# Mixture-of-experts stage: last batch's routing moved to VectorE, a fifth buffer of rows, rows asked for ahead of weights

**Profile.** One profiled execution on the slowest core, in us unless ns is written; L12 is line 12 of the kernel. 1 busy time (PEld: TensorE's weight loads), 2 busy tenths in 40 slices (PEclk: granted clock), 3 DMA queues, 4 the chain that ended last, 5 costly groups with the idle time before them and its releaser, 6 DMA issues. The chain is left out here.

```text
span 1155.6 us, 22679 instructions
## 1 busy us (share of the span) xinstructions
PE 1016.4 (88%) x6632; PEld 419.9 (36%) x6636; DVE 941.6 (81%) x2158; ACT 785.2 (68%) x1717; POOL 668.6 (58%) x1250
## 2 busy tenths in 40 slices
PE   5899978999999999998989889998898888899892
PEld 4676742223222222222322222222232222666671
DVE  7777755899999889898898988989889981479774
ACT  1466630398888878888788887888878787334340
POOL 6733332322675756757566675666756445777875
PEclk9999998899999999999999999999999999999996
DMA  6100004523514335142351423514234005457650
GB/s 157 32 1 0 0 25 86 111 57 57 111 47 86 89 63 111 44 89 82 69 112 38 95 78 74 110 35 99 76 76 107 25 18 178 118 181 213 179 163 23
DMA packets 101753, 95.74 MB, mean 83 GB/s; under 512 B 20029, under 2 KB 92926, under 8 KB 101640
## 3 DMA queue, kind: packets, MB, share of 16 engines
q1 hardware_dynamic: 95032, 81.48, 30.2%
q0 software_dynamic: 5312, 12.73, 3.1%
q10 hardware_dynamic: 1296, 0.20, 0.1%
HBM read 50.82 MB, written 42.52 MB: 81 GB/s over the span
## 5 line engine op out<-in xcount | busy, mean ns | idle before, releaser
L1540 DVE TENSOR_REDUCE a_mx<-ps_x 128x1 f32<-128x512 f32 x1024 | 638.1, 683 | 58.8 <-PE ps_x L1024 53.9
L1129 ACT ACTIVATE a_prob<-ps_s 128x512 f32<-128x512 f32 x1024 | 543.1, 604 | 84.2 <-PE ps_s L1031 76.1
L1024 PE MATMUL ps_x<-ks,a_qs 48*128 48x512 bf16 x1024 | 329.9, 386 | 56.8 <-DVE a_mx L1540 50.6
L1031 PE MATMUL ps_s<-a_qs,ks 50*128 50x512 bf16 x1024 | 328.3, 385 | 8.7 <-ACT a_prob L1129 8.2
L1046 PE MATMUL ps_o<-a_prob,vaug 128*32 128x512 f32 x2048 | 273.6, 606 | 0.0
L1024 PEld LDWEIGHTS ps_x<-ks,a_qs 48*128 48x128 bf16 x1024 | 73.7, 93 | 363.0 <-DVE a_mx L1540 285.9
L1820 ACT ACTIVATE vg_t<-ps_s,x_tok 128x512 f32<-128x512 f32 (+1 forms) x60 | 36.3, 634 | 85.6 <-issue 55.4
L1709 POOL DMA_INDIRECT out<-vaug,e_ids x70 | 77.1, 1101 | 19.5 <-issue 19.5
L1031 PEld LDWEIGHTS ps_s<-a_qs,ks 50*128 50x128 bf16 x1024 | 72.6, 93 | 41.8 <-ACT a_prob L1129 36.8
L1300 POOL TENSOR_TENSOR x_tok<-x_tok,a_vg_tok 128x512 f32<-128x512 f32 x15 | 19.5, 1301 | 109.6 <-ACT a_vg_tok L1134 109.6
L1293 POOL DMA_INDIRECT rows<-a_row,a_pos_i x64 | 65.1, 1017 | 28.5 <-issue 15.5
(11 more groups left out here) (289 smaller groups left out, 1616.8 us busy)
## 6 DMA issues: line engine op xcount, KB each, us to landing
stacks<-a_parts SPq DMA_DIRECT2D x192, 128.0 KB, 2.4
a_qs<-stacks SPq DMA_DIRECT2D x64, 192.0 KB, 4.6
ks<-stacks SPq DMA_DIRECT2D x64, 192.0 KB, 5.0
x_tok<-rows SPq DMA_DIRECT2D x15, 520.0 KB
rows<-vg_t SPq DMA_DIRECT2D x7, 520.0 KB
a_qk<-in_L_ffn_W SPq DMA_DIRECT2D x14, 256.0 KB
a_z<-in_L_ffn_W SPq DMA_DIRECT2D x7, 256.0 KB
a_z_t<-in_L_ffn_W SPq DMA_DIRECT2D x7, 256.0 KB
```

The lines of the kernel that those rows point to most:

```text
L1024: pe.matmul(ps_x[:, bank(b, n), :], qs[b % 2][own, pair, qt * P:(qt + 1) * P], ks[b % 2][own, pair, :], start=True, stop=True).then_inc(mx ...
L1031: pe.matmul(ps_s[:, bank(i, n), :], ks[r][own, pair, kt * P:(kt + 1) * P], qs[r][own, pair, :], start=True, stop=True).then_inc(qk_mm, 1)
L1129: act.activation(prob[:, (s // 2) % RING, u % 4, :], ps_s[:, bank(i, u), :], ACT.Exp, scale=SCALE).then_inc(exp_done, EXP_STEP)
L1540: dve.tensor_reduce(mx[:, half, col:col + 1], ps_x[:, bank(b, n), :], AX.X, ALU.max)\
```

**Timings so far.**

| what | us |
|---|---|
| time, median of 3 runs | 1156.46 (1155.78 to 1157.24) |
| the profiled execution, its own time | 1157.35 |
| its span in the trace | 1155.6 |
| TensorE busy | 1016.4 (88%) |
| VectorE busy | 941.6 (81%) |
| ScalarE busy | 785.2 (68%) |
| GpSimd busy | 668.6 (58%) |
| TensorE, VectorE, GpSimd busy, 950 to 1000 | 45.59, 9.43, 33.14 |
| TensorE, VectorE, GpSimd busy, 1000 to 1050 | 42.25, 38.60, 37.83 |
| TensorE, VectorE, GpSimd busy, 1050 to 1100 | 46.10, 41.42, 38.33 |
| TensorE, VectorE, GpSimd busy, 1100 to 1156 | 31.46, 34.14, 33.55 |

**Computes.**

```python
x = _layer_norm(src + attn, ln1_g, ln1_b)
keys = (x @ router_w + router_b)[..., 0]
expert_idx = jnp.remainder(jnp.floor(keys).astype(jnp.int32), N_EXPERTS)
for e in range(N_EXPERTS):
    h = jax.nn.relu(x @ W1[e] + b1[e])          # 128 -> 512
    y = h @ W2[e] + b2[e]                       # 512 -> 128
    ff_out = ff_out + jnp.where((expert_idx == e)[..., None], y, 0.0)
return _layer_norm(x + ff_out, ln2_g, ln2_b)    # and the caller adds its own x
```

**Modification.** For the last sequence, the norm, the router's key and the choice of expert are computed by VectorE (`last_rows`) in place of GpSimd; GpSimd keeps one step of it (the power for the inverse standard deviation). TensorE does block 1 ahead of the last "rk" matmuls and block 2 behind them (before: both ahead), and VectorE does block 1 behind the last ranks; GpSimd's order of sends and inverse deviations at the start of the stage is changed to suit. The second norm's beta is added to the residual when the row is made, by GpSimd, so that one addition (line 1994) leaves VectorE's work on each block. The rows get a fifth buffer. SyncE's load is split in two, and it asks for the rows of block j ahead of the weights of block j - 1. Hunks that only add a semaphore, a third row of `route_i`, or the condition `i < B` around GpSimd's share of the last sequence are left out, in part.

```diff
             sp.wait_ge(scattered, 16 * T * (B - 2))
-            for j in range(ex.EARLY):
-                if j == 2:
-                    ex.sp_pad_behind(sp)
-                    sp.wait_ge(pv_mm, (B - 1) * (SLOTS // 2))
+            for j in range(2):
+                ex.sp_rows(sp, j)
+                ex.sp_weights(sp, j)
+            ex.sp_pad_behind(sp)
+            sp.wait_ge(pv_mm, (B - 1) * (SLOTS // 2))
+            ex.sp_rows(sp, 2)
+            for j in range(3, ex.NB):
                 if j == ex.EARLY - 1:
                     sp.wait_ge(scattered, 16 * T * B)
                     ex.sp_pad_ends(sp)
-                ex.sp_load(sp, j)
-            sp.wait_ge(ex.table_done, 3)
-            sp.wait_ge(ex.padded, 16 * (2 * E - 1))
-            for j in range(ex.EARLY, ex.NB):
+                if j == ex.EARLY:
+                    sp.wait_ge(ex.table_done, 3)
+                    sp.wait_ge(ex.padded, 16 * (2 * E - 1))
                 if ex.tiles[j] < ex.T:
                     sp.wait_ge(ex.table_done, 4)
-                ex.sp_load(sp, j)
+                ex.sp_rows(sp, j)
+                ex.sp_weights(sp, j - 1)
+            ex.sp_weights(sp, ex.NB - 1)
...
             ex.pe_layer2(pe, 0)
             ex.pe_block(pe, 1)
-            ex.pe_block(pe, 2)
             body(B + 1, (B + 1) % 2)
-            for j in range(3, ex.NB):
+            for j in range(2, ex.NB):
...
+                    if i < B:
+                        wait(pool, stat2_done, T * i)
+                        passed()
...
-                    pool.tensor_copy(row[:, :, D:2 * D], x_tok[:, tokens(i - 1), :]).then_inc(res_done, 1)
+                    pool.tensor_tensor(row[:, :, D:2 * D], x_tok[:, tokens(i - 1), :], bcast_rows(ex.ln_gb[:, 1, :]), ALU.add)\
+                        .then_inc(res_done, 1)
...
-                    if i == B:
-                        ex.pool_rstd(pool, 0)
...
             steps(nc.gpsimd, body, B)
-            ex.pool_block(pool, 1)
-            ex.pool_rstd(pool, 2)
+            ex.pool_rstd(pool, 0)
             find_places(B - 1)
             send_rows(B - 1, range(0, T // 2))
-            ex.pool_out(pool, 1)
-            ex.pool_rstd(pool, 3)
+            ex.pool_rstd(pool, 1)
             send_rows(B - 1, range(T // 2, T))
+            for j in (2, 3):
+                ex.pool_out(pool, j - 2)
+                ex.pool_rstd(pool, j)
             ex.pool_out(pool, 2)
             for j in range(4, ex.NB):
...
+            def last_rows():
+
+
+                dve.wait_ge(stat2_done, T * B)
+                for t in range(T):
+                    dve.bn_aggr(mean_var[:, t, :], stats2[:, t, :]).then_inc(last_step, 1)
+                dve.wait_ge(last_step, T)
+                dve.tensor_scalar(vareps2[:], mean_var[:, :, 1], EPS, None, ALU.add).then_inc(mean2_step, MEAN_STEPS)
+                dve.wait_ge(key_step, 9 * (B - 1))
+                dve.wait_ge(hot_done, B - 1)
+                dve.wait_ge(pos_done, B - 1)
+                dve.wait_ge(rstd2_done, B)
+                for t in range(T):
+                    dve.tensor_scalar(tnorm[:, t, :], r_in[:, t, :], mean_var[:, t, 0:1], rstd2[:, t:t + 1],
+                                      ALU.subtract, ALU.mult).then_inc(tnorm_done, 1)
+                dve.wait_ge(tnorm_done, T * B)
+                dve.tensor_tensor(tnorm[:], tnorm[:], bcast_rows(ln_g), ALU.mult).then_inc(x2_step, 1)
+                dve.wait_ge(x2_step, 2 * B - 1)
+                dve.wait_ge(scattered, 16 * T * (B - 1))
+                dve.sem_inc(ex.dve_passed, 1)
+                dve.tensor_tensor(row[:, :, 0:D], tnorm[:], bcast_rows(ln_b), ALU.add).then_inc(x2_step, 1)
+                dve.wait_ge(x2_step, 2 * B)
+                dve.tensor_tensor(tnorm[:], row[:, :, 0:D], bcast_rows(rw), ALU.mult).then_inc(key_step, 1)
+                dve.wait_ge(key_step, 9 * (B - 1) + 1)
+                dve.tensor_reduce(route[:, 0, :], tnorm[:], AX.X, ALU.add).then_inc(key_step, 7)
+                dve.wait_ge(key_step, 9 * (B - 1) + 8)
+                dve.tensor_scalar(route[:, 1, :], route[:, 0, :], router_b[:, 0:1], None, ALU.add).then_inc(key_step, 1)
+                dve.wait_ge(key_step, 9 * B)
+                dve.tensor_copy(route_i[:, 0, :], route[:, 1, :]).then_inc(last_step, 1)
+                dve.wait_ge(last_step, T + 1)
+                dve.tensor_tensor(route[:, 2, :], route_i[:, 0, :], route[:, 1, :], ALU.is_gt).then_inc(last_step, 1)
+                dve.wait_ge(last_step, T + 2)
+                dve.tensor_tensor(route_i[:, 1, :], route_i[:, 0, :], route[:, 2, :], ALU.subtract).then_inc(last_step, 1)
+                dve.wait_ge(last_step, T + 3)
+                dve.tensor_scalar(route_i[:, 2, :], route_i[:, 1, :], E - 1, None, ALU.bitwise_and).then_inc(last_step, 1)
+                dve.wait_ge(last_step, T + 4)
+                dve.tensor_tensor(hot[:, T:2 * T, :], route_i[:, 2, :].rearrange("p (t a) -> p t a", a=1)
+                                  .broadcast_to([P, T, E]), e_iota[:], ALU.is_equal).then_inc(hot_done, 1)
...
                     if i == B and s == ROUTE // 2:
+                        last_rows()
                         ex.dve_block(dve, 0)
...
-            ex.dve_block(dve, 1)
             body(B + 1, (B + 1) % 2)
             dve.wait_ge(misc_free, used(B + 1, "rk"))
             ex.dve_counts(dve)
-            ex.dve_block(dve, 2, ex.dve_late_filled)
-            ex.dve_block(dve, 3, ex.dve_late_pairs)
-            ex.dve_block(dve, 4, ex.dve_late_experts)
-            ex.dve_block(dve, 5, ex.dve_late_rows)
-            ex.dve_block(dve, 6, ex.dve_half_counts)
-            ex.dve_block(dve, 7, ex.dve_half_table)
-            for j in range(8, ex.NB):
+            ex.dve_block(dve, 1, ex.dve_late_filled)
+            ex.dve_block(dve, 2, ex.dve_late_pairs)
+            ex.dve_block(dve, 3, ex.dve_late_experts)
+            ex.dve_block(dve, 4, ex.dve_late_rows)
+            ex.dve_block(dve, 5, ex.dve_half_counts)
+            ex.dve_block(dve, 6, ex.dve_half_table)
+            for j in range(7, ex.NB):
                 ex.dve_block(dve, j)
...
-        self.ROWS = ROWS = 4
+        self.ROWS = ROWS = 5
...
+        self.rows.append(part(values, at + T * D + wide, wide).rearrange("p (t w) -> p t w", t=T))
...
-    def sp_load(self, sp, j):
-        io, E, block_w = self.io, self.E, self.block_w
-        at, w, r, tiles = slice(self.entry[j], self.entry[j] + 1), j % self.RING, j % self.ROWS, self.tiles[j]
+    def sp_weights(self, sp, j):
+        io, E = self.io, self.E
+        at, w = slice(self.entry[j], self.entry[j] + 1), j % self.RING
         e = sp.value_load(self.table[0:1, 0, at], min_val=0, max_val=E - 1)
         one = bass.ds(e, 1)
         if j >= self.RING:
@@ -1735,6 +1784,10 @@
         sp.dma_start(self.w1[w], io.W1[one].rearrange("a p f -> p (a f)")).then_inc(self.weights_in[w], 16)
         sp.dma_start(self.w2[w], io.W2[one].rearrange("a (f p) d -> p (a f) d", p=P)).then_inc(self.weights_in[w], 16)
         sp.dma_start(self.biases[w], self.biases_all[:, one, :].rearrange("p a n -> p (a n)")).then_inc(self.weights_in[w], 16)
+
+    def sp_rows(self, sp, j):
+        E, block_w = self.E, self.block_w
+        at, r, tiles = slice(self.entry[j], self.entry[j] + 1), j % self.ROWS, self.tiles[j]
         start = sp.value_load(self.table[0:1, 1, at], min_val=0, max_val=E * self.seg + (E - 2) * block_w)
         if j >= self.ROWS:
             sp.wait_ge(self.result_done, j + 1 - self.ROWS)
@@ -1990,9 +2043,7 @@
                               ALU.subtract, ALU.mult).then_inc(self.tn_done, 1)
         dve.wait_ge(self.tn_done, done + T)
         dve.tensor_tensor(tn, tn, self.bcast(self.ln_gb[:, 0, :], T), ALU.mult).then_inc(self.affine, 1)
-        dve.wait_ge(self.affine, 2 * j + 1)
-        dve.tensor_tensor(tn, tn, self.bcast(self.ln_gb[:, 1, :], T), ALU.add).then_inc(self.affine, 1)
-        dve.wait_ge(self.affine, 2 * j + 2)
+        dve.wait_ge(self.affine, j + 1)
         dve.tensor_tensor(self.result[r][:, 0:T], tn, rows[:, :, D:2 * D], ALU.add).then_inc(self.result_done, 1)
```

More of the change, by code:

```diff
@@ L749, in attention_program @@
         route = sb("route", [P, 8, T])
-        route_i = sb("route_i", [P, 2, T], I32)
+        route_i = sb("route_i", [P, 3, T], I32)
         apart = sb("apart", [P, T, E])
@@ L806, in attention_program @@
         key_step = sem("key_step")
+        last_step = sem("last_step")
         res_done = sem("res_done")
@@ L1339, in body @@
                 if on(i, -1):
-                    wait(pool, stat2_done, T * i)
-                    passed()
-                    mean_and_variance(stats2, mean2_step, MEAN_STEPS * (i - 1), shift2[:], -1.0, vareps2[:])
+                    if i < B:
+                        wait(pool, stat2_done, T * i)
+                        passed()
+                        mean_and_variance(stats2, mean2_step, MEAN_STEPS * (i - 1), shift2[:], -1.0, vareps2[:])
```

(15 more changed lines are left out.)

**After the run.** Change in run time: +0.31%.

| kernel | time, us |
|---|---|
| before, median of 26 runs | 1156.76 (1154.63 to 1159.28) |
| changed, median of 26 runs | 1160.07 (1155.76 to 1165.54) |
| ratio | 1.0031 (95% interval 1.0021 to 1.004) |
| profiled execution of the changed kernel, its own time and span | 1160.82, 1159.1 |

The change made the kernel slower by 3.3 us, where 13.5 us less had been forecast. These are the lines of the timeline of TensorE in the changed kernel that answer to the earlier trace rows: start, duration, line, tiles.

A forecast was written before the change was run, and what follows sets the result against it. TensorE alone would be 16.6 us earlier, with GpSimd nearest its limit from about 1000 on; 16.6 + 1, less about 4 held back by GpSimd and VectorE, is 13.5 us: 1143 us expected, range 1136 to 1150.

The forecast's parts named there:

- Beta on VectorE: Expert blocks: the beta addition leaving VectorE, about 0.7 us a block, is hidden behind TensorE except some 1 us in the tail.
- the fifth buffer: Later expert blocks: a buffer comes free too late, largest stop 2.79 us; a fifth removes stops of about 4.6 us.
- The wait for the one-hot tile: Expert stage: TensorE's 4.86 us wait and slowed matmuls, 6.9 us, go as VectorE finishes the tile about 14 us sooner.
- The last scatter: Blocks 4 to 8: 34.9 us where 29.8 are needed; block 8's rows wait for it; doing it earlier removes 5.1 us.
- The tail: End of the expert stage: the only place where taking the beta addition off VectorE shows, some 1 us gained.
- The 4 us that the prediction took off: Expert stage: about 4 us of the gain held back by GpSimd and by VectorE's later start on block 0.
- Sends getting longer: GpSimd's sends, crowded by row and weight loads: 0.2 us more for each of 74 gives 1158 us; slower had chance 0.03.

**Why the prediction was wrong.**

**The main cause.** The forecast was 13.5 us less; the changed kernel took 1160.07 us for 1156.76, 3.3 more. It is slower because the addition of beta, moved from VectorE's expert blocks to GpSimd, stands in the attention pipeline of every sequence ahead of the subtraction (the split of q and k into parts) that ScalarE waits for. It takes 1.27 us where the copy took 0.61. The attention is 16.65 us longer for it (expert block 0 starts at 997.11 instead of 980.46), and this outweighs 13.8 us gained behind it. With the same addition on the same engine, put behind the choice of experts, the kernel took 1142.37 us, beside 1155.79 for the kernel before. With nothing but that addition moved in the kernel before, the attention was 16.9 us longer; with the copy put back in the changed kernel, expert block 0 started at 977.74; with a second, useless copy of 0.61 us at that place, the kernel before took 1167.93 instead of 1155.79 us.

**How 0.66 us become 1.3 us a sequence.** VectorE's first operation on the ranks marks the sequences. From 12 intervals the mean is 48.23 us before and 49.56 after. Three marks of each, before and changed:

```profile
799.30 0.16 DVE L1505 TENSOR_TENSOR a_place<-ps_m,count 128x16 f32<-128x16 f32 x1
...
847.80 0.17 DVE L1505 TENSOR_TENSOR a_place<-ps_m,count 128x16 f32<-128x16 f32 x1
...
896.04 0.16 DVE L1505 TENSOR_TENSOR a_place<-ps_m,count 128x16 f32<-128x16 f32 x1
```
```profile
813.55 0.17 DVE L1553 TENSOR_TENSOR a_place<-ps_m,count 128x16 f32<-128x16 f32 x1
...
863.77 0.17 DVE L1553 TENSOR_TENSOR a_place<-ps_m,count 128x16 f32<-128x16 f32 x1
...
912.68 0.16 DVE L1553 TENSOR_TENSOR a_place<-ps_m,count 128x16 f32<-128x16 f32 x1
```

Of the 12, the five in which the granted clock stayed at 2.4 GHz are 0.4 to 0.7 us longer than the same ones before, 0.55 in the mean: about the addition's own time. The seven in which it fell to 1.2 GHz are 1.6 to 2.1 us longer, 1.9 in the mean. 5 x 0.55 + 7 x 1.9 is 16.1, and the 12 are 15.9 us longer together, of the 16.65. A stop of TensorE of 0.89 to 1.19 us, waiting for ScalarE, ended less than 2 us ahead of each fall. The same stop stands in the other five (0.89 or 0.90 us), without a fall. The Trainium skill, "TensorE: Matmul & The Clock Gate", Part 1, describes a gate that sets the array's clock by how busy the array has been. The trace agrees with that in part: no fall in the kernel before, where TensorE was busy for 3.36 us of the four around the first stop, and seven in the changed one, where it was 2.69. But 2.70 us of four stand ahead of stops without a fall too, so the busy time does not tell the two kinds apart. Over the runs the falls go with the loss: seven with 16.65 us, six with 16.9 (beta alone moved; one of them lasted about twice as long), two with 9.0 (the second copy), and none where the copy was back or the addition came later. That the longer stop brings the falls on is read from this and from the order of events; what picks the sequences stays open, and no run held the clock.

**The step that failed.** The prediction treated beta as something that leaves VectorE, and left out what it adds: GpSimd's copy of the residual becomes an addition in all 16 sequences, all through the attention, ahead of the stretch that the prediction looked at. The step left out is the term for the attention: it stands at nothing in the sum, without a reason, and measured 16.65 us. The diff showed the line, and the profile of the kernel before had both durations, by groups from 320 to 940:

```profile
L1382 POOL TENSOR_TENSOR a_row<-a_tnorm,rows_b 128x512 f32<-128x512 f32 x13 | 16.5, 1271 | 0.0
...
L1356 POOL COPY a_row<-x_tok 128x512 f32<-128x512 f32 x13 | 8.0, 612 | 0.0
```

Two inputs of that size take GpSimd 1.27 us, the copy 0.61 us. Even so, 16 x 0.66 is only 10.6 us; the falls of the clock would not have been in that sum. The Trainium skill, "GPSIMD Engine Reference", section 3.1, explains the difference by the read port that two inputs share; the two durations agree in direction with it. GpSimd was busy for only 58% of the span of the kernel before. It is idle for 5.7 us a sequence in one piece, but behind the choice of experts, waiting for ScalarE, and not at this place.

**Beta on VectorE, said to be hidden behind TensorE but for 1 us in the tail, and the fifth buffer, put at 4.6 us.** Wrong: beta is worth 8 us in the expert stage (161.6 us with it back on VectorE, 153.6 in the changed kernel, 153.4 with the addition late). VectorE's loop over a full block takes 7.45 us with it and 6.72 without, and TensorE's 7.45. The late rows were read as a lack of buffers; for the most part they were late because VectorE's results were. From block 8 to block 19 it is 75.1 us before and 69.3 in the changed kernel. With beta alone moved, four buffers and the old order of loads (the weights of a block ahead of its rows), it is 68.7. With the fifth buffer but beta back on VectorE it is 74.7 in the new order and 72.7 in the old. So beta brings most of this gain, and the fifth buffer 0.4 to 2.4 us. With beta back, TensorE still waited 9.1 us for weights when rows were asked for ahead of weights, and 6.7 us ahead of its transposes in the old order, for a stage of 161.6 and 161.7 us.

**The wait for the one-hot tile, 6.9 us.** Right: 7.0. From block 1 to block 4 it took 22.5 us instead of 29.5. VectorE needs 8.5 us from the statistics to the tile (1003.74 to 1012.27), GpSimd took 22 (987.09 to 1009.07), so the tile came 13.5 us sooner, for a forecast of 14.

**The last scatter, 5.1 us.** Not gained, and misread: from block 4 to block 8 it took 34.8 us after 34.9. In the kernel before at most 1.8 of the 5.1 us lay at the rows of block 8, which wait for the last scatter. The other 3.3 lay at blocks 5 and 6, where ScalarE's ReLU began late. In the changed kernel the wait for block 8's rows is gone, but ScalarE began the ReLU of block 5 5.35 us after layer 1 instead of 1.1, TensorE was idle for 2.05 us, and layer 2 took 6.53 us instead of 3.74, partly at the lower clock (0.57 in 1044 to 1048). The profile names nothing that ScalarE waited for, and the cause stays open.

**The tail, 1 us, and the sum.** The tail is right: 0.9 us. That the expert stage as a whole gained 13.8 us for a forecast of 13.5 is luck, since other terms made it up: routing, buffers and order together are worth 5.9 us of it in the traces (167.5 against 161.6 with beta back on VectorE; 4.9 us of the whole time by the medians), and beta's 8 us stand in the place of the buffers and the scatter. The 4 us that the prediction took off for GpSimd and VectorE were not measured apart.

**Sends getting longer**, the way named for a result on the other side, did not occur: 1071 ns a send, 1101 before.

**What to carry to other kernels.**

When a step is moved out of a late stage by folding it into an earlier operation, price it where it lands: how often it runs there, and which engine's next wait stands behind it in the same queue. An engine with idle time in every period is free only in the place where the idle time lies; here 0.66 us a sequence cost 16.65 us ahead of the split of q and k, while behind the choice of experts it cost nothing in the profiled execution (expert block 0 at 975.34, even earlier than the 980.46 before; 2.4 us of that go with the copy that had left the queue there too, since with the copy in place the changed kernel had it at 977.74). And where loads come late, look first at what releases their buffers: a loop that goes at 7.45 us beside one of 7.45 us leaves no time to catch up.

**What was not expected of the hardware.**

A stop of TensorE longer by 0.66 us (0.89 instead of 0.23) went with a fall of the granted clock from 2.4 to 1.2 GHz in seven of 12 sequences, which cost about 1.3 us more each time, and with none in the other five, though TensorE had been as busy ahead of the stop (2.64 to 2.70 us of four in these five and in six of the seven; 2.40 in one). The kernel before has stops of 0.85 to 1.22 us in the same stretch, at other places, where TensorE waits for VectorE, and no fall. The runs of the changed kernel also spread more (1155.76 to 1165.54 us) than those of the kernel before (1154.63 to 1159.28). Their mean granted clock goes the same way: 0.977 in the two fastest, 0.970 to 0.973 in the four slowest. In which sequences it fell is known for the profiled executions alone.
